# Two waits on GpSimd in the loop of a decoder-layer kernel: low values after the third apply, low mix after the second mix

**Profile.** The page is one execution under the profiler, slowest core; times in us unless marked ns, Lnnn a source line. Parts: engine busy times, 40 slices in busy tenths (PEclk is TensorE's granted clock), DMA queues, the critical chain, the costliest instruction groups (busy, mean ns, idle before and its releaser), DMA issues.

```text
span 620.3 us, 13545 instructions
## 1 busy us (share of the span) xinstructions
PE 539.3 (87%) x4327; PEld 445.5 (72%) x4327; DVE 434.6 (70%) x923; ACT 337.7 (54%) x684; POOL 276.0 (44%) x320
## 2 busy tenths in 40 slices
PE   7498997989899798989888979889898989798996
PEld 6385766777778577776867768677777686676785
DVE  4178594968877596969697896969696979563320
ACT  3251555657484556666574838465665657454511
POOL 5036113345454446354553535364635553525353
PEclk9699999999999899999999999999999999989999
DMA  5546536462737456462636455565637453612300
GB/s 121 102 90 111 75 87 113 98 118 73 144 61 166 65 113 122 97 132 82 124 71 138 77 115 118 95 120 104 128 85 124 114 97 88 114 36 64 97 26 18
DMA packets 74473, 60.88 MB, mean 98 GB/s; under 512 B 16032, under 2 KB 72384, under 8 KB 74432
## 3 DMA queue, kind: packets, MB, share of 16 engines
q1 hardware_dynamic: 74432, 60.36, 48.3%
HBM read 17.57 MB, written 12.85 MB: 49 GB/s over the span
## 4 chain that ended last, share of the span: by engine, by line
PE 38%; DMA 18%; DVE 17%; SPq 12%; issue 8%; POOL 3%; ACT 3%; DVEq 0%; POOLq 0%; ACTq 0%
PE work L883 9%; PE tailb L883 8%; PE score L1000 6%; DVE mx L1167 6%; DMA hden<-o_dram 5%; PE outb L1015 5%; PE max L988 5%; SPq L485 4%; DMA QX<-QS 3%; DMA QX<-mxT 3%; DVE act L1193 3%; DMA OR<-r_dram 2%; DMA cin<-in_ctx 2%; DMA o_dram<-OU 2%; PE work L891 2%
## 5 line engine op out<-in xcount | busy, mean ns | idle before, releaser
L1167 DVE TENSOR_REDUCE mx<-max 128x2 f32<-128x512 f32 x256 | 166.8, 681 | 13.7 <-PE max L988 11.4
L782 ACT ACTIVATE E<-score 128x512 f32<-128x512 f32 x256 | 144.9, 597 | 44.9 <-PE score L1000 41.4
L988 PE MATMUL max<-KX,QX 128*128 128x512 f32 x256 | 104.5, 442 | 17.9 <-DVE mx L1167 8.8
L1000 PE MATMUL score<-QX,KX 128*128 128x256 f32 x512 | 97.7, 295 | 19.4 <-DMA QX<-mxT 11.2
L1000 PEld LDWEIGHTS score<-QX,KX 128*128 128x128 f32 x512 | 78.0, 191 | 34.1 <-ACT E L782 14.8
L988 PEld LDWEIGHTS max<-KX,QX 128*128 128x128 f32 x256 | 45.6, 189 | 47.7 <-DVE mx L1167 31.8
L1015 PE MATMUL outb<-E,VX 128*32 128x256 f32 x1024 | 67.7, 391 | 0.0
L664 POOL TENSOR_TENSOR OD<-OD,OR 128x256 f32<-128x256 f32 x32 | 23.4, 732 | 73.4 <-DMA OR<-r_dram 48.2
L1015 PEld LDWEIGHTS outb<-E,VX 128*32 128x32 f32 x1024 | 28.0, 111 | 23.5 <-issue 5.9
L685 POOL TENSOR_TENSOR step<-act 128x512 f32<-128x512 f32 x16 | 16.6, 1040 | 63.2 <-ACT act L814 63.2
L1115 DVE SCALAR_TENSOR_TENSOR h<-x,mv,rs 128x256 f32<-128x256 f32 x64 | 39.3, 654 | 5.0 <-POOL rs L633 4.9
(11 more groups left out here) (159 smaller groups left out, 1184.4 us busy)
## 6 DMA issues: line engine op xcount, KB each, us to landing
KX<-KS SPq DMA_DIRECT2D x96, 128.0 KB, 4.1
QX<-QS SPq DMA_DIRECT2D x96, 128.0 KB, 4.6
o_dram<-OU SPq DMA_DIRECT2D x32, 256.0 KB, 2.1
xin<-in_x SPq DMA_DIRECT2D x16, 256.0 KB, 2.8
x1b_late<-x1b SPq DMA_DIRECT2D x16, 256.0 KB, 3.3
OD<-o_dram SPq DMA_DIRECT2D x32, 128.0 KB
OR<-r_dram SPq DMA_DIRECT2D x32, 128.0 KB
out<-ff SPq DMA_DIRECT2D x16, 256.0 KB, 4.1
```

Source lines behind the costliest of these rows:

```text
L782: act_e.activation(E[:, h % PB, :], scoreb[h % 2][:, :], ACT.Exp, scale=HEAD_SCALE).then_inc(exp_done, 1)
L988: ins = pe.matmul(max_bank(name)[:, :], QX[n][:, i, tile(t)], KX[n][:, i:H:HB, :], start=True, stop=True)
L1000: ins = pe.matmul(scoreb[h % 2][:, T * t:T * (t + 1)], KX[n][:, h, tile(t)], QX[n][:, h % HB, :], start=True, stop=True)
L1167: dve.tensor_reduce(mx[:, t, i:H:HB], max_bank(name)[:, :].rearrange("p (h k) -> p h k", h=2), AX.X, ALU.max).then_inc(max_taken, 1)
```

**Old kernel.**

| what | value |
| --- | --- |
| median of 3 runs | 624.35 us |
| the profiled execution, and its span | 622.13 us, 620.3 us |
| TensorE matmul (PE) | 539.3 us busy (87%) |
| VectorE (DVE) | 434.6 us busy (70%) |
| ScalarE (ACT) | 337.7 us busy (54%) |
| GpSimd (POOL) | 276.0 us busy (44%) |
| chain that ended last | PE 38%, DMA 18%, DVE 17%, SyncE's queue 12%, POOL 3% |

**Computes.**

```python
x = x + self_attention(_layernorm(x))            # one head of 256; softmax over the queries (axis=1)
x = x + cross_attention(_layernorm(x), ctx_512)  # 16 heads of 16, with biases
x = x + ffn(_layernorm(x))                       # token-shift channel mix

def ffn(x):
    x_prev = jnp.concatenate([jnp.zeros((B, 1, C), x.dtype), x[:, :-1, :]], axis=1)
    xr = mu_r * x + (1.0 - mu_r) * x_prev
    xk = mu_k * x + (1.0 - mu_k) * x_prev
    r = jax.nn.sigmoid(xr @ W_r.T)
    return r * (jnp.square(jax.nn.relu(xk @ W_k.T)) @ W_v.T)
```

**Patch.** In the loop alone (where `b` is an expression of the loop's counter and no integer), GpSimd's `v_lo` first waits for the count of `LN[3]`'s applies that the same pass of the loop brings, and `mix_lo0` first waits for the second mix of its own batch. `mix_lo0` waits for ScalarE's high part of the first mix as before. Nothing else differs.

```diff
+            def in_loop(b):
+                return not isinstance(b, int)
+
             def mix_low(b, n):
                 pool.wait_ge(mix_hi[n], b + 1)
...
                 elif name == "v_lo":
+                    if in_loop(b):
+                        pool.wait_ge(LN[3]["s_h"], b - 2)
                     low_of(v_full, V, b, v_hi, v_split)
...
                 elif name == "mix_lo":
+                    if in_loop(b) and k == 0:
+                        pool.wait_ge(mix_ready[1], b + 1)
                     mix_low(b, k)
```

**After the run.** Faster: a run takes 0.96% less time than it did.

The changed kernel took 617.6 us, the median of 13 runs (611.97 to 619.78), against 624.37 us for the kernel before (617.02 to 627.76, 13 runs). The ratio is 0.9904, with a 95% interval from 0.9878 to 0.9931: about 6 us less. All ratios here are of fast runs alone, a run more than 1.5% above the fastest of its kernel counting as slow; among the four kernels of the experiments this matters for the last, where it leaves out six of twelve runs.

A forecast was written before the change was run, and what follows sets the result against it. TensorE, working about 30 us of a pass of some 34, waits partly for VectorE; of 2.0 us regained there, 1.1 us a pass over eight passes takes about 9 us off 624.35, giving 615.5 us, range 609.5 to 621.5.

The forecast's parts named there:

- VectorE was held up by GpSimd: Third apply and second mix, stretched while both engines read SBUF, give VectorE back 1.00 and 1.04 us a pass.
- GpSimd's delay costs nothing: GpSimd starts low values about 1 us, low mix about 0.7 us later, but idles afterwards; TensorE needs neither result soon.
- it removes most of the 1.8 us of waits for VectorE: TensorE's waits ahead of the turn and for a free maximum bank, 1.8 us a pass together, mostly go.
- The count of passes: The loop's gain of 1.1 us a pass was counted for eight passes, about 9 us.
- the score products' wait for the maxima that transfers move may grow: TensorE's 4.7 us in four passes, through SyncE's queue and two transfers that VectorE releases only in part, may grow.
- both halves of VectorE's time as one: Whatever lengthens VectorE's dense work from the third apply to the turn comes out in TensorE's waits for VectorE.
- The way to the other side, the stretch only moved: Delayed low parts hold up GpSimd or meet other VectorE operations; gate product waits about 0.6 us a pass more, about 629 us.

The follow-up runs named there:

- the four kernels of the experiments: Against the kernel before: low values' wait alone, 0.9988; low mix's wait alone, 0.9922; both waits with longer second mix, 1.0015; both with longer third apply, 0.9887.
- the last: Both waits, plus two more VectorE operations of the apply's shape ahead of each third apply in the loop; 0.9887 of the kernel before (0.9844 to 0.9930).

**Why the prediction was right in its mechanism and too large in its sum.**

615.5 us was forecast, from 609.5 to 621.5; 617.6 us was measured, 0.9904 of the time before, or about 6 us off where 9 were counted. The main cause: with GpSimd's low mix held back, VectorE's second mix takes 0.87 us in place of 1.92, and so the maxima behind it are taken in time; TensorE's wait for a free maximum bank (a bank of PSUM whose products VectorE reduces to maxima), 3.0 us in four passes, is gone, and a pass of the loop takes 33.20 us in place of 33.77. With GpSimd's wait for the second mix alone the kernel measured 0.9922 of the time before (0.9899 to 0.9945). With both waits and 0.8 us of other work put ahead of each second mix on VectorE, it measured 1.0015, and 2.2 us of the bank waits in four passes were back. The traces show 4.1 us gained in the loop's eight passes and about 1 us behind it; what the rest of the 6 us is, no run shows. So the measured time lies nearer to the forecast than the forecast's sum for the loop deserves, and that part is luck.

- **That VectorE was held up by GpSimd, and would get back 1.00 us at the third apply and 1.04 us at the second mix, was right, but not in all eight passes.** From 215 to 480 us of the changed kernel's trace no third apply or second mix is stretched any more. In the first two of the loop's eight passes the second mix had not been stretched before either, and TensorE had no wait for VectorE at a bank there. VectorE's busy time fell by 13.6 us with the same instructions: eight times 1.00 and six times 1.04 make 14.2 us, and eight times both would be 16.3. The page "SBUF — State Buffer" of the Trainium skill says in its section "SBUF: two separate sides" that VectorE and GpSimd share a pair of ports by an exclusive lock, that a VectorE operation with two SBUF inputs needs it against a GpSimd operation that reads SBUF, and that the one that starts first holds it to its end. This case's traces agree: the single apply that started 0.07 us behind GpSimd's low values (346.97 us, 1.28 us long) took 1.49 us where its like takes 0.48, and ended 0.28 us behind them:

```profile
347.04 1.49 DVE L1115 SCALAR_TENSOR_TENSOR h<-x,mv,rs 128x256 f32<-128x256 f32 x1 [0.25 <-POOL rs L633]
```

- **That GpSimd's delay costs nothing was right.** It now waits 4.1 us in four passes for the apply and 9.5 us for the second mix, but its waits for ScalarE fell, ahead of `step`, the token shift that opens its pass, from 10.7 to 5.7 us, and in these four passes TensorE has no wait for GpSimd.
- **The step that failed was "it removes most of the 1.8 us of waits for VectorE".** That sum had two waits in it, 0.75 us a pass for a bank and 1.08 us ahead of the turn, which is TensorE's transposition of the reduced maxima. Only the first was VectorE being late. The second is 4.3 us in four passes before and after, and in all four kernels of the experiments. The timeline of the changed kernel shows why (TensorE's maxima, VectorE's reductions, the turn):

```profile
358.34 0.72 PE L995 MATMUL max<-KX,QX 128*128 128x512 f32 x2
358.77 1.29 DVE L1174 TENSOR_REDUCE mx<-max 128x2 f32<-128x512 f32 x2 [0.27 <-PE max L995]
360.12 0.39 PE L980 MATMUL max<-ident,mx 128*16 128x128 f32 x2 [1.06 <-DVE mx L1174]
```

  VectorE itself stands 0.27 us waiting for TensorE's last maxima, and the turn comes right behind them in TensorE's order; it must wait for the reductions of these, however early VectorE is. The trace of the kernel before had it already:

```profile
365.52 1.29 DVE L1167 TENSOR_REDUCE mx<-max 128x2 f32<-128x512 f32 x2 [0.28 <-PE max L988]
```

- **The count of passes failed too.** The forecast took its gain eight times. The bank wait stood in six passes of the loop alone; these gained 0.64 us each, and the first two 0.28 us together.
- **That the score products' wait for the maxima that transfers move may grow was right, and its size small.** It went from 4.7 to 5.7 us in four passes, 0.25 us a pass. So 0.75 less 0.25, and 0.15 less wait for the moved queries (3.2 to 2.6 us in four passes), makes 0.65 us, against the 0.64 us that each of the six passes gained; the forecast had 1.1.
- **The forecast took both halves of VectorE's time as one,** saying that whatever lengthens its work from the third apply to the turn comes out in TensorE's waits. They aren't worth the same. With GpSimd's wait for the apply alone the kernel measured 0.9988 (0.9962 to 1.0014) and a pass of 33.76 us: 0.56 us of the regained time went into waiting for ScalarE's high part of `PT`, a factor of the self-attention's product, and the second mix, still 1.91 us, left the bank wait at 3.0 us.
- **The way to the other side, the stretch only moved, did not come.** The fear was that the delayed operations meet others of VectorE. GpSimd's low mix now runs beside VectorE's attention output, which reads one input from PSUM, and that takes 0.88 us, against 0.86 us where it ran alone.

**What to carry to other kernels.**

An operation that is longer than its like of the same shape in the same trace is worth a look at what the neighbouring engine does in that microsecond; a wait on an engine with slack can take the collision away, here at no cost that the traces show. Count the passes in which the operation really is longer: here the mix was in six of eight. And price it by the waits of the engine that sets the pass, one by one: a wait that is the time between a result and its use in a strict order stays, however early the other engine is. Where two such collisions lie in one chain, look for the next wait behind each of them; here, each taken away by itself, only the one directly ahead of TensorE's bank wait paid.

**What the runs showed of the hardware that was not expected.**

- A collision is not a sharing of the rate: one of the two VectorE operations of a pair keeps 0.47 us and the other takes about 1.5 us, while GpSimd's own operation goes from 1.28 to 1.41 us beside the mix and stays at 1.28 us beside the apply.
- An operation of VectorE with one input in PSUM isn't touched: beside GpSimd's low mix (1.29 us) the attention output takes 0.88 us for its two parts, against 0.86 us alone.
